# The sums of squares of the query features as two rounded products, with VectorE's work of a step in another order

### What is the reference?

```python
def _positive_random_feature_map(v, omega):
    f = jnp.minimum(v @ omega, CLAMP_MAX)
    l2 = jnp.maximum(jnp.linalg.norm(v, axis=-1, keepdims=True), EPS)
    norm_term = jnp.maximum(jnp.exp(-0.5 * l2 * l2), EPS)
    return norm_term * jnp.exp(f)
...
Q = heads(x @ Wq) * scale
Q_phi = _positive_random_feature_map(Q, omega_q)
QKV = jnp.einsum('bhsm,bhmd->bhsd', Q_phi, KV)
QK_ones = jnp.einsum('bhsm,bhm->bhs', Q_phi, K_ones)
attn = QKV / QK_ones[..., None]
```

### Which lines change?

The square of the projected queries is made twice on ScalarE, once in fp32 (`q2`) and once rounded (`q2s`, part 0). VectorE takes the difference of both as a second rounded part. TensorE multiplies `half`, now rounded as well, with both parts in turn into the same sum. On VectorE the sum with the mixed rows and its statistics (now `finish`) come behind `split_phi`, and the reciprocal `invert` stands at the end of the step before, ahead of the choosing and of the split of x.

```diff
-        half = fixed(ctx, nc, "qr_half", [P, P])
+        half = fixed(ctx, nc, "qr_half", [P, P], F32R)
...
+        q2s = fixed(ctx, nc, "qr_q2s", [P, 2, 2, W], F32R)
...
-                nc.scalar.activation(qT[:, i % 2, 0:wide(i)], pq[:, 0:wide(i)], ACT.Copy)
-                nc.scalar.activation(q2[:, i % 2, 0:wide(i)], pq[:, 0:wide(i)], ACT.Square).then_inc(kept, 1)
+                nc.scalar.activation(q2[:, i % 2, 0:wide(i)], pq[:, 0:wide(i)], ACT.Square)
+                nc.scalar.activation(q2s[:, i % 2, 0, 0:wide(i)], pq[:, 0:wide(i)], ACT.Square)
+                nc.scalar.activation(qT[:, i % 2, 0:wide(i)], pq[:, 0:wide(i)], ACT.Copy).then_inc(kept, 1)
...
+            def split_square(i):
+                w = wide(i)
+                dve.wait_ge(kept, i + 1)
+                nc.vector.tensor_tensor(q2s[:, i % 2, 1, 0:w], q2[:, i % 2, 0:w], q2s[:, i % 2, 0, 0:w].bitcast(F32),
+                                        ALU.subtract).then_inc(squared, 1)
...
                 nc.vector.tensor_tensor(x1[:, place_of(r), 0:D], xs[:, s, :], ac[:, s, 0:D], ALU.add).then_inc(based, 1)
+
+            def finish(r):
+                s, n = r % 2, OWNER[r]
                 dve.wait_ge(based, r + 1)
                 dve.wait_ge(mixed, r + 1)
...
+            split_square(0)
             for s in range(STEPS):
-                if tile(s, QUOT) is not None:
-                    invert(s - QUOT)
                 if chunk(s, 0) is not None:
                     argue(s)
...
                 if tile(s, QUOT) is not None:
                     split_phi(s - QUOT)
+                if tile(s, MIX) is not None:
+                    finish(s - MIX)
+                if chunk(s, -1) is not None:
+                    split_square(s + 1)
+                if tile(s, TOTAL) is not None:
+                    invert(s - TOTAL)
                 if lot(s, LIFT) is not None:
                     choose(lot(s, LIFT), 0)
...
                 nc.tensor.matmul(pf[:, 0:w], omega[:, :], qT[:, i % 2, 0:w], start=True, stop=True)
-                nc.tensor.matmul(pn[:, 0:w], half[:, :], q2[:, i % 2, 0:w], start=True, stop=True).then_inc(featured, 1)
+                pe.wait_ge(squared, i + 1)
+                for a in range(2):
+                    last = nc.tensor.matmul(pn[:, 0:w], half[:, :], q2s[:, i % 2, a, 0:w], start=(a == 0), stop=(a == 1))
+                last.then_inc(featured, 1)
```

More of the change, by code:

```diff
@@ L1433, in query_rows @@
         (v, aggregated, turned, taken, scored, routed, rooted, lifted, gapped, weighed, stacked, prefixed, slotted, sent_to,
-         numbered, summed_w, blank_set, meant) = sems(
+         numbered, summed_w, blank_set, meant, squared) = sems(
             ctx, nc, "qr", "v aggregated turned taken scored routed rooted lifted gapped weighed stacked prefixed slotted sentto "
-                           "numbered summedw blankset meant")
+                           "numbered summedw blankset meant squared")
         block = ctx.enter_context(nc.Block())
```

### What did one profiled run look like?

How to read it: one execution, slowest core, us unless ns; L and a number is a source line. 1 busy time by engine, 2 the same in 40 slices (tenths; PEclk the granted TensorE clock), 3 DMA queues, 4 the chain that set the end, 5 groups by cost and what they waited for, 6 DMA issues and landing times. The chain is left out here.

```text
span 2998.1 us, 37651 instructions
## 1 busy us (share of the span) xinstructions
PE 2446.6 (82%) x12088; PEld 1903.8 (64%) x12088; DVE 1706.2 (57%) x3132; ACT 969.8 (32%) x1841; POOL 1191.2 (40%) x1145
## 2 busy tenths in 40 slices
PE   1888378888888888885599999799999956888887
PEld 0666355555665555563498988477777745666665
DVE  5655267777777777775222232466766753554454
ACT  1333011111111111110233332343444316666665
POOL 1333477777777777770000000001112242444444
PEclk9999689999999999997799999899999968999999
DMA  6577588888888888881645320233344446787776
GB/s 233 196 250 249 167 249 260 257 257 263 263 258 260 256 257 264 259 251 41 206 135 148 101 81 1 75 117 129 124 156 160 146 151 159 155 173 150 149 159 99
DMA packets 262623, 544.54 MB, mean 182 GB/s; under 512 B 47087, under 2 KB 79471, under 8 KB 262452
## 3 DMA queue, kind: packets, MB, share of 16 engines
q0 software_dynamic: 103312, 316.04, 39.6%
q1 hardware_dynamic: 159140, 226.40, 23.1%
HBM read 351.22 MB, written 191.25 MB: 181 GB/s over the span
## 5 line engine op out<-in xcount | busy, mean ns | idle before, releaser
L733 POOL DMA_INDIRECT ea_rows<-vtab,ea_ix x784 | 762.3, 972 | 238.9 <-issue 234.0
L917 PE MATMUL ea_pn<-ea_rows,ea_hot 128*97 128x264 f32 x1568 | 513.0, 410 | 143.5 <-DVE ea_rows L807 137.3
L918 PE MATMUL ea_px<-ea_rows,ea_hot 128*97 128x264 f32 x1568 | 502.5, 404 | 0.0
L807 DVE TENSOR_TENSOR ea_rows<-ea_rows,ea_pb 128x2048 f32<-128x2048 f32 x196 | 445.6, 2273 | 1.7
L917 PEld LDWEIGHTS ea_pn<-ea_rows,ea_hot 128*97 128x97 f32 x1568 | 259.0, 172 | 256.7 <-DVE ea_rows L807 168.2
L918 PEld LDWEIGHTS ea_px<-ea_rows,ea_hot 128*97 128x97 f32 x1568 | 271.0, 173 | 102.6 <-issue 16.2
L1965 POOL DMA_INDIRECT out_dram<-ex_y,ex_to x128 | 210.7, 1646 | 303.6 <-DVE ex_y L2066 274.8
L1516 POOL DMA_INDIRECT xe<-qr_x,qr_at x98 | 102.3, 1044 | 480.0 <-DVE qr_at L1746 452.6
L861 ACT ACTIVATE ea_sums<-ea_pn 97x264 f32<-97x264 f32 x196 | 76.5, 390 | 609.2 <-PE ea_px L918 609.0
L491 PE MATMUL pn_pV<-c_wval,pn_xT 128*128 128x264 f32 x784 | 197.6, 409 | 37.0 <-ACT pn_xT L342 37.0
L2099 PE MATMUL ex_ph<-ex_xTs,ex_w1s 128*128 128x512 f32 x768 | 194.3, 403 | 15.7 <-DVE ex_y L2066 14.2
(11 more groups left out here) (319 smaller groups left out, 3894.2 us busy)
## 6 DMA issues: line engine op xcount, KB each, us to landing
acc<-ea_sums SPq DMA_DIRECT2D x196, 198.0 KB
xe<-ks_blank POOLq DMA_DIRECT2D x8, 4144.0 KB
ex_x<-xe SPq DMA_DIRECT2D x32, 1036.0 KB, 5.2
acc<-pn_blank SPq DMA_DIRECT2D x7, 1848.0 KB
qr_ac<-acc SPq DMA_DIRECT2D x49, 264.0 KB
vtab<-pn_v SPq DMA_DIRECT2D x49, 260.0 KB, 3.5
pn_x<-in_x SPq DMA_DIRECT2D x49, 256.0 KB, 5.0
xnT<-pn_xT SPq DMA_DIRECT2D x49, 256.0 KB, 4.6
```

The source lines that it names most:

```text
L733: pool.indirect_dma_start(out=rows[:, q, t, 0:VW], out_offset=None, in_=dram["vtab"], in_offset=bass.IndirectOffsetOnAxis(ap=ix[:, q, t:t ...
L807: nc.vector.tensor_tensor(part, part, bc(weight.unsqueeze(3), [P, GT, H, HF]), ALU.mult).then_inc(scaled, 1)
L917: nc.tensor.matmul(pn[g % 2][0:WR + 1, 0:VH], hot[:, g % 2, s, :], rows[:, q, t, 0:VH], start=(s == 0), stop=(s == GT - 1))
L918: last = nc.tensor.matmul(px[g % 2][0:WR + 1, 0:VH], hot[:, g % 2, s, :], rows[:, q, t, VH:AW], start=(s == 0), stop=(s == GT - 1))
```

### How fast was the old version?

| | before |
|---|---|
| median of 3 runs | 2997.21 us |
| lowest and highest | 2992.86 and 2999.93 us |
| the profiled execution's own time | 2999.76 us |
| its span | 2998.1 us |
| PE busy in the span | 2446.6 us (82%) |
| DVE busy | 1706.2 us (57%) |
| ACT busy | 969.8 us (32%) |
| POOL busy | 1191.2 us (40%) |

### Faster or slower?

Run time went down by 1.2%.

The changed kernel takes 2961.12 us (median of 4 runs, 2959.60 to 2964.95) against 2997.97 us before (4 runs, 2992.86 to 2999.93). The ratio is 0.9882 with a 95% interval of 0.9864 to 0.9899, so it is faster by 1.2%, or 36.85 us.

What follows compares the result with a forecast made beforehand. The prediction took TensorE to bound the query stage, and took 19 us for the cheaper products and 12 us for the earlier reciprocal off 2997 us, giving 2966 us, between 2953 and 2984 us.

Steps and rivals of the forecast that it cites:

- 19 us for the products: Query stage, TensorE: two rounded products replace the plain one, 0.39 us less per step over 48 full and four narrow steps.
- 12 us for the order: Transposes into qr_pb: an earlier reciprocal on VectorE removes half of TensorE's 23.5 us wait for qr_recw.
- The idle time of VectorE: Query stage: 121.6 us idle waiting for qr_pn, 2.4 us per step, so the 0.66 us subtraction fits off the path.
- The way to the other side: VectorE's reciprocal a microsecond late every step: 52 steps lose 50 us, about 3016 us; chance 0.04 of slower by over 0.2%.

### Why was the prediction right, and why its terms were not?

The main cause of the measured gain of 36.85 us is the place of the reciprocal in VectorE's order. With the new order alone and the plain product the kernel took 2965.40 us against 2995.71 us before, 30 us less; with the whole change and only the reciprocal put back to the start of the next step it took 2989.23 us, 6.5 us less than before. The rounded products are the small part: alone, in the old order, they took the kernel to 2991.53 us, 4 us less.

The prediction was 2966 us, with 2953 to 2984; measured were 2961.12 us. Direction and time are right. But it summed 19 us for the products and 12 us for the order, and the runs show 3 to 9 for the first and 27 to 33 for the second, by the medians, the ratios and the stage (the time from the first `qr_pq` to the experts), and with or without the other part. The sum held by luck: two errors cancelled.

In what follows the mix is the product `qr_pm`, and the split of x is VectorE's subtraction of 2.29 us in every fourth step. In every eighth step VectorE also chooses for a lot of rows, and in the step behind it counts the lot.

- **The wait for the reciprocals was halved by a wrong argument.** The prediction said that the steps which place a lot would keep the wait, and counted half of 23.5 us. The trace of the kernel before has no such wait in a placing step: in the 41 steps with a full chunk and a mix, all waits, ten with 20.2 us together, stand in the step behind a split of x, 1.07 to 1.09 us where only the split went ahead of the reciprocal and 2.83 to 2.84 where the choosing did too (1.86 and 2.66 in the first two). All these steps were mended: over the stage the wait fell from 29.9 us to 5.5 with the order alone.
- **The clock was left out of the sum.** Four of those ten waits, the ones of 2.83 and 2.84 us, were followed by a mix of 4.57 to 4.59 us instead of 3.01, and in one of them the granted clock was 0.50 (1.2 GHz) in the middle of it and 1.00 (2.4 GHz) once it was over. That is 4 × 1.58, about 6.3 us, which the wait's own row does not show. With the order alone no mix of those 41 steps is slow; in the changed kernel one is, after a wait of 1.30 us. The Trainium skill, "TensorE: Matmul & The Clock Gate", section "What's actually happening", has these two clock levels, the lower one for an engine that was idle and the upper one for a busy one; the trace agrees on the levels, with 0.50 and 1.00 in its windows, and has the lower one behind an idle time of 2.84 us, though not behind every such time.
- **The gain of the order is smaller than the wait and the clock together,** 24.4 + 6.3 us, by a wait that grew: TensorE now waits 14.1 us instead of 9.0 for the counting of a lot, with the order alone. 24.4 + 6.3 − 5.1 is 25.6 us, an estimate, and the stage lost 593.84 − 566.97 = 26.9.
- **The price of the products was right per step and wrong as a sum.** 0.39 us per steady step is what was forecast and what the trace shows. But 48 times that is not on the path. In the five steps behind a split of x and a choosing the time is 10.09 us with either product, as the reciprocals become the limit; in the old order each of the ten waits behind a split of x grew by some 0.4 us, the saving itself. The seven steps ahead of the first mix took 37.98 us before and 38.44 after. And VectorE's subtraction, which the prediction took to fit off the path, delays the counting of a lot. Without the subtraction, both products taking the rounded part, the kernel took 2951.51 us, some 10 us less than with it (8 by the ratios to before, 0.9854 and 0.9882; the stage 552.21 against 557.89 us, of which 1.6 us are one mix at the lower clock). With the plain product and all the added work it took 2970.00 us, and the step with the counting 11.90 us instead of 11.30. So from the order alone, 566.97 us for the stage, cheaper products without the subtraction bring 14.8 us and the change keeps 9.1 of them.
- **The idle time of VectorE was the wrong proof that its work is free.** 121.6 us idle before one line, 2.4 us per step, is a mean. VectorE's load is not even. In a step with a choosing before the change it ran without a gap from 2146.13 us, where the choosing begins, until beyond 2151.30, where TensorE's wait of 2.84 us ended; in a step with a count after the change from 2136.68 until beyond 2143.53, where a wait of 1.30 us ended. There it sets when TensorE may go on. And its idle time need not be free: in a step with a split of x and no choosing, before the change, it stood idle for 1.73 us ahead of the split, waiting for ScalarE, with the reciprocal listed behind.
- **The way to the other side did not come.** A reciprocal that is late in every step would have cost 50 us; in the changed kernel the steady steps have no wait at `qr_pb` at all. The danger showed only in part: nine of the 41 steps have waits of 0.19 to 0.39 us there, under 3 us in all. In the old order, with the products alone, four steps with a count got waits of 0.80 to 0.84 us for the reciprocals, 3.3 us in all, as the subtraction stands ahead of them.
- **Moving the sum with the mixed rows** behind the split of the divided features has no part that shows: with it put back the kernel took 2956.23 us, a ratio of 0.9878 against 0.9882.

The busy time of the product itself would have been no help in this: the group of `qr_pn` is busy for 50.5 us before and 50.4 after, while the products and the one ahead of them take 0.39 us less from start to start. The Trainium skill, "Perfetto Trace Analysis", section "Identifying the Most-Contended Engine", says that matmul busy time is not a good measure of how close a kernel is to the roofline, because pipelined instructions look smaller in the trace. That is not about the price of one product, but here too, by those numbers, the busy time does not show what the pipeline saved.

What stays open: where in the 3 to 9 us the price of the products lies. The medians of the order alone and of the whole change differ by 4.3 us, their ratios by 0.27% (8 us), the stages by 9.1 us, and their intervals overlap. ScalarE's second square was never taken out alone; it is part of the 3 us by which the stage grew when the added work came to the order alone (566.97 to 569.83 us). And why the clock fell behind some waits and not behind others of the same length is not shown.

### What carries over to other kernels?

When engines walk in step, look for a short instruction that another engine waits for and that stands behind a long one nobody waits for yet: here 0.20 us behind 2.29 us. Read the waits of a line by the step in which they fall, not as a sum over the stage, and add what the clock loses where it falls behind them. A faster instruction brings its saving only in the steps where its engine is the limit; list the other kinds of steps before multiplying by their number.

### What did the runs show of the hardware?

- A step with a wait of TensorE of 2.84 us took 4.65 us longer than a steady one: the granted clock was still 1.00 in the wait and up to 2152 us, 0.7 us after TensorE had gone on, and then 0.66, 0.50, 0.50 and 0.63 in the four microseconds from 2152 to 2156 us. It did not follow every such wait: one of 2.66 us, in the kernel before, and one of 3.21 us, with the reciprocal put back, had a mix of 3.01 us behind them, while in the changed kernel one of four waits of 1.30 us was followed by a mix of 4.58 us.
- A plain fp32 product of 128x512 took 0.86 us from start to start and a rounded one 0.237 us, and with two rounded ones in place of a plain one, and the product ahead of them, 1.72 us became 1.33.
- The records of a product's single pass do not show that: `qr_pn` had 568 ns per record on average before and 566 after.
